# The attention's outputs moved between the scores and the contexts on TensorE

**Profiler page.** One profiled execution on the slowest core, in us unless ns is written; L12 is line 12 of the kernel. 1 busy time (PEld: TensorE's weight loads), 2 busy tenths in 40 slices (PEclk: granted clock), 3 DMA queues, 4 the chain that ended last, 5 costly groups with the idle time before them and its releaser, 6 DMA issues.

```text
span 1089.9 us, 20994 instructions
## 1 busy us (share of the span) xinstructions
PE 892.0 (82%) x6059; PEld 714.4 (66%) x6059; DVE 797.5 (73%) x3228; ACT 678.1 (62%) x1923; POOL 597.1 (55%) x669
## 2 busy tenths in 40 slices
PE   3231259999979999999999999999999615999991
PEld 3121147777757888888778887787877514777771
DVE  6888738888847666667776677767777766888883
ACT  7221147777756877777777777677776304777771
POOL 1256625666665444454456754576756751666554
PEclk9655569999989999999999999999999856999996
DMA  9914726777645000000004000000000002777764
GB/s 325 353 43 143 286 77 228 239 243 261 206 142 192 2 2 2 2 2 2 1 2 170 17 12 2 2 16 17 11 2 17 26 30 75 239 238 245 265 220 145
DMA packets 58593, 122.67 MB, mean 113 GB/s; under 512 B 8296, under 2 KB 33264, under 8 KB 51568
## 3 DMA queue, kind: packets, MB, share of 16 engines
q1 hardware_dynamic: 47760, 100.38, 27.0%
q0 software_dynamic: 9984, 20.73, 5.6%
q10 hardware_dynamic: 736, 0.22, 0.1%
HBM read 77.67 MB, written 43.63 MB: 111 GB/s over the span
## 4 chain that ended last, share of the span: by engine, by line
PE 69%; DVE 14%; POOL 7%; issue 6%; ACT 2%; DMA 1%; POOLq 0%; DVEq 0%; SPq 0%; ACTq 0%
PE pair L791 9%; PE pair L809 9%; PE pair L843 7%; PE pair L820 7%; PE pair L731 4%; PE pair L732 4%; PE pair L733 4%; PE pair L700 3%; PE pair L702 3%; PE pair L701 3%; PE pair L711 3%; PE pair L712 3%; PE pair L719 3%; POOL pair_out L526 2%; POOL lists L518 2%
## 5 line engine op out<-in xcount | busy, mean ns | idle before, releaser
L573 POOL TENSOR_TENSOR big<-big,row_rec 128x256 f32<-128x256 f32 (+1 forms) x256 | 206.4, 828 | 224.0 <-DVE row_rec L1630 223.6
L1035 ACT ACTIVATE big<-xg_mem,neg_max 128x128 f32<-128x128 f32 (+1 forms) x512 | 226.8, 444 | 138.0 <-DVE neg_max L1571 138.0
L526 POOL DMA_INDIRECT pair_out<-yout_mem,row_i x184 | 189.5, 1030 | 154.7 <-DVE yout_mem L1499 111.0
L1571 DVE CUSTOM_DVE_ANT_0 xg_mem<-pair,later 128x128 f32<-128x128 f32 (+1 forms) x512 | 152.4, 354 | 82.5 <-PE pair L791 82.5
L518 POOL DMA_INDIRECT lists<-rec,pos_i x128 | 129.9, 1015 | 96.0 <-DVE pos_i L1256 61.7
L954 ACT ACTIVATE big<-pair,bias_at 128x512 f32<-128x512 f32 x184 | 126.8, 689 | 72.4 <-PE pair L702 68.4
L1480 DVE TENSOR_TENSOR ring_lo<-big,ring_hi 128x512 fp32r<-128x512 f32 x184 | 127.5, 694 | 53.1 <-ACT ring_hi L959 42.9
L791 PE MATMUL pair<-xg_mem 64*128 64x256 f32 (+1 forms) x1024 | 119.0, 351 | 0.5 <-DVE neg_max L1571 0.5
L791 PEld LDWEIGHTS pair<-xg_mem 64*128 64x128 f32 x1024 | 88.7, 187 | 39.8 <-issue 31.9
L843 PE MATMUL pair<-ident,big 128*128 128x128 f32 x768 | 106.6, 276 | 2.4 <-POOL big L573 2.3
L1035 ACT ACTIVATION_READ_ACCUMULATOR big<-xg_mem,neg_max 128x1 f32 x512 | 95.6, 187 | 0.0
(11 more groups left out here) (268 smaller groups left out, 2006.5 us busy)
## 6 DMA issues: line engine op xcount, KB each, us to landing
wring_mem<-wrec SPq DMA_DIRECT2D x46, 1024.0 KB, 6.9
lists<-empty SPq DMA_DIRECT2D x46, 264.0 KB, 5.1
xg_mem<-lists SPq DMA_DIRECT2D x46, 264.0 KB, 2.8
stage_mem<-pair_out SPq DMA_DIRECT2D x14, 512.0 KB, 7.5
wrec<-wring_mem SPq DMA_DIRECT2D x4, 1024.0 KB, 10.1
wrec<-att_w SPq DMA_DIRECT2D x4, 1024.0 KB, 11.1
pair_out<-yout_mem,row_i POOLq DMA_INDIRECT x184
x_tok<-in_x SPq DMA_DIRECT2D x4, 512.0 KB, 11.0
```

The source lines that it names most:

```text
L526: G.indirect_dma_start(pair_out[:, :], to, yout[n % 2][:, q, :], None).then_inc(y_stored[n % 2], 16)
L573: last = G.tensor_tensor(p_sb[k][:, :, cols], p_sb[k][:, :, cols], r, ALU.mult)
L1035: last = A(p_sb[k][:, j, cols], s_sb[k][:, j, cols], ACT.Exp, bias=neg_max[:, k, j, t:t + 1], scale=-1.0, accum_out=row_sum[:, k, j, t:t + 1])
L1571: last = V.tensor_tensor_reduce(s_sb[k][:, j, cols], s_bank[j][:, cols], later[:, cols], 1.0, 3e38, ALU.add, ALU.min, accum_out=neg_max[:, ...
```

**Timings so far.**

| | before |
|---|---|
| median of 3 runs | 1092.83 us |
| profiled execution | 1091.99 us, span 1089.9 us |
| PE, DVE, ACT, POOL busy | 82%, 73%, 62%, 55% of the span |
| granted TensorE clock, mean | 0.914 (1.00 in the attention) |
| 640 to 680 us: PE, DVE, ACT busy | 39.73, 29.26, 29.74 of 40 us |
| PE on the chain that ended last | 69% |
| L791, L809, L820, L843 on that chain | 9%, 9%, 7%, 7% |

**Reference program.**

```python
x = x + 0.5 * ffn(layernorm(x))    # 8 experts, the top 2 by hyperbolic distance, gelu, weighted sum
x = x + attn(layernorm(x))
x = x + 0.5 * ffn(layernorm(x))

def attn(x):                       # 16 heads of 64
    kv = (x @ w_kv_down) @ w_kv_up
    k, v = kv[..., :1024], kv[..., 1024:]
    q = x @ w_q
    att = softmax(causal(q @ k^T / 8))
    return (att @ v) @ w_out
```

**Modification.** In a slot of the attention PE does the outputs of unit i-1 between the scores (and counts) and the contexts of unit i, with the waits they had. In the second sparse stage the third group's fetch (tiles 16 to 23) waits for the blocks that hold all tokens routed up to tile 28, 21 blocks where it waited for 19; the other groups' numbers are as they were.

```diff
-        GROUP_BLOCKS = [[(TOP * P * (t0 + m) - E) // BLOCK + E for t0, m in gs] for gs in BACK_GROUPS]
+        def begun(f, tile):
+
+            end = min(t0 + m for t0, m in TOKEN_GROUPS[f] if t0 + m >= tile)
+            return (TOP * P * end - E) // BLOCK + E
+
+        GROUP_BLOCKS = [[begun(f, t0 + m) for t0, m in gs] for f, gs in enumerate(BACK_GROUPS)]
...
                 g = counted(i)
                 if g is not None:
                     positions_two(g, i)
+                if live(i - 1):
+                    n, k, b, h = i - 1, (i - 1) % 2, (i - 1) // PAIRS, (i - 1) % PAIRS
+                    pe.wait_ge(ctx_done, n + 1)
+                    if n == 0:
+                        pe.wait_ge(att_loaded[1], 16 * 2)
+                    if h == 0 and b > 0:
+                        pe.wait_ge(x_added, b)
+                    for t in range(QT):
+                        last = T.matmul(o_bank[:, t * P:(t + 1) * P], ctx_sb[k][:, t * P:(t + 1) * P], w_out_sb[:, h, :],
+                                        start=h == 0 and t == 0, stop=h == PAIRS - 1, skip_group_check=True)
+                    last.then_inc(o_mm, 1)
                 if live(i):
                     n, k, b, h = i, i % 2, i // PAIRS, i % PAIRS
                     for sem_pt in pt_done:
...
                     last.then_inc(pv_mm, 1)
-                if live(i - 1):
-                    n, k, b, h = i - 1, (i - 1) % 2, (i - 1) // PAIRS, (i - 1) % PAIRS
-                    pe.wait_ge(ctx_done, n + 1)
...
-                    last.then_inc(o_mm, 1)
                 if live(i + 4):
```

**Estimate beforehand.** TensorE was taken to bound the kernel in the attention. From 1092.8 us, 21 us for the added change of shape less 7 us of shorter waits gave 1107 us, range 1085 to 1116.

**Outcome.** Slower: a run takes 1.4% more time than it did.

The changed kernel takes 1107.79 us (median; 1107.24 to 1108.38), beside 1092.97 us for the kernel before in the same session. The ratio is 1.0135, with a 95% interval of 1.0119 to 1.0151: slower by 14.8 us. The profiled execution has a span of 1105.6 us, 15.7 more than before, at the same mean granted clock of 0.914.

The account below looks back on a forecast made before the run.

Parts of the forecast that it names:

- What bounds the attention: Attention: TensorE bounds the kernel, busy 39 to 40 of every 40 us, a slot's pieces following without a gap.
- The fourth change of shape: Attention slot, outputs between scores and contexts: first projection matmul pays 0.14 to 0.20 us more, 18 to 26 us over all.
- How many slots pay: Attention: the added price of the first projection matmul was charged in 128 slots, 18 to 26 us in all.
- The relief of the waits: TensorE's waits ahead of the contexts, 16.8 us in 22: at most 14 us saved, 7 us counted as an estimate.
- The fetch at the end: Two more blocks waited for ahead of one fetch: nothing counted, as a later fetch waits for all blocks.
- The way to the other side: Projection's weights load while contexts still run: no surcharge, waits shrink by 7 us, to 1086 us; faster given 0.22.

**Why the prediction was right, and which terms were off.**

**What bounds the attention.** The prediction said that TensorE sets the pace there and has no gap in a plain slot. The changed kernel shows the same: from the first scores to the last outputs TensorE is busy for 558.95 of 576.90 us. Before, it was busy for 537.99 of 561.70, which is 38.3 of every 40 us; the "39 to 40" that the prediction named holds for most stretches of its middle, not for all of it.

**The fourth change of shape: the main cause of the loss.** Scores use 64 rows of the array, contexts 64 columns, the rest all of it. The prediction read from the kernel before that work behind a change of shape pays some 0.14 to 0.20 us, and that outputs between scores and contexts make four such changes in a slot instead of three. The first projection matmul went from 0.12 us behind the outputs to 0.32 us behind the contexts, a plain slot from 4.36 to 4.55 us, and TensorE's busy time in the attention rose by 21.0 us with the same instructions, where 18 to 26 were forecast. Each added change cost 0.19 to 0.20 us, the upper end of what was read. The 0.64 us of the outputs and the 0.80 us of the contexts stayed as they were in a plain slot. A kernel with the outputs in their old place, but three projection matmuls between scores and contexts, took 1109.67 us with the surcharge on the first of those three; one with the outputs between two halves of the scores, a fifth change, took 1137.61 us, and the two halves cost 0.20 us more than the whole.

The weight loads show the same 0.20 us. Before, the first projection's load started while the outputs still ran (they end at 656.49 on the chain):

```profile
656.22 0.19 PEld L731 LDWEIGHTS pair<-seq_hl,att_w 128*128 128x128 f32 x1
```

In the changed kernel it starts 0.07 us ahead of the end of the contexts (663.52):

```profile
663.45 0.19 PEld L736 LDWEIGHTS pair<-seq_hl,att_w 128*128 128x128 f32 x1 [0.17 <-issue]
```

What started 0.27 us ahead of its matmul's turn now starts 0.07 ahead, which is 0.20 us less. That the late load makes the surcharge fits these rows, but no run separates the two. The Trainium skill, TensorEngine Tiling (Array Packing), Key Properties, says that a change of the tiling mode, as against a change of tile within a mode, drains TensorE. The traces agree as far as they go: each added change cost 0.19 to 0.20 us here. The draining itself is not seen in them.

**How many slots pay.** The prediction charged all 128. Count for each matmul record only the time by which it moves the end of TensorE's work on. Then the first projection matmul behind the outputs took 0.12 us in 123 slots before, and behind the contexts it took 0.31 to 0.32 us in 124 slots after; its line cost 24.1 us more in all. The outputs cost 1.5 us less by the same count, the contexts 1.3 less, and smaller differences bring the sum to 21.0. A part of that is seen: in a slot with counts for the routing the outputs now follow whole-array work, and they took 0.55 us there instead of 0.64; and a slot in which the contexts no longer wait spends 0.80 us on them instead of 0.87. The rest is not traced. So 21 us, the middle of the forecast, was met to the decimal partly by luck: the slots paid the upper end of the price that was read, and some 3 us that the prediction had not counted came back elsewhere.

**The relief of the waits.** The prediction took 7 of at most 14 us off, since contexts that run later also delay the vector engine; the 7 was an estimate that no row gave. The 14 was too high a limit as well, since more than half of the waits were shorter than the 0.64 us of the outputs, and such a wait can shrink only by its own length. The waits ahead of the contexts fell by 7.8 us, from 16.8 to 9.0. TensorE's idle time in the whole attention fell by 5.8 only, because other waits grew: the transposes waited 3.4 us for the normalized weights of attention from POOL (GpSimd) instead of 2.3, and the last counts 3.4 instead of 2.5. The delay of the vector engine is there as well. Its copy of the contexts waited for them 2.9 us in all before, and now (the group's busy time, mean ns, then the idle time ahead of it and what ended most of that):

```profile
L1587 DVE COPY big<-pair 128x256 f32<-128x256 f32 x128 | 54.3, 424 | 27.9 <-PE pair L825 27.2
```

These 27.2 us lie off the path: TensorE waits less than before all the same.

**The fetch at the end.** The prediction counted nothing for the two more blocks. With that part alone the kernel took 1092.60 us, a ratio of 1.0003 (0.9993 to 1.0013). In the changed kernel the third group's rows come in later, but from the start of the last scattered store's transfer to the end of the span there are 13.2 us (1092.37 to 1105.6), and there were 13.1 before (1076.80 to 1089.9).

**The sum.** Busy time up 21.0, idle time down 5.8: the attention is 15.2 us longer, and the kernel 14.8 us slower. The prediction's 21 less 7 made 14, and 1107 us. The way to the other side that it named, weights that load under the contexts so that no surcharge appears, did not happen: none of the 124 slots had its first projection matmul below 0.31 us.

**Where the expectations were off.** With the outputs ahead of the scores there are three changes of shape again, and 1085 to 1094 us were expected; 1099.36 us were measured. The shapes came out as said (outputs 0.44, first projection 0.31), but the scores then start 0.44 us later, and what DVE, ACT and POOL do with them does too. TensorE waited for the values' copy (29 times, up to 0.17 us each) and for the next sequence's tokens (5.3 us instead of 0.3). With the outputs between the halves of the scores, 1137.61 us against 1125 to 1135 expected, the 0.20 us came out as said, and 29 `values` matmuls took some 4 us more there as well.

**What to carry to other kernels.**

Where matmuls on parts of the array alternate with whole-array ones, count the changes of shape in a round before moving a piece: the price of a piece is in its neighbours, and here one more change per slot cost 21 us to save 6 us of idle time. A wait is better filled with work of the shape that stands on one of its sides, without splitting a run of like shapes (argued from these prices; no run here tried it). Check also what the piece that is pushed back feeds: pushing the scores back by 0.44 us, with the outputs ahead of them, made new waits, while pushing the contexts back by 0.64 us made the waits ahead of them shorter on balance.

**What was not expected of the hardware.**

The surcharge is nearly the same in each direction that was tried: 0.19 to 0.20 us for whole-array work behind 64-column contexts (0.12 to 0.31 or 0.32), 0.19 behind 64-row scores (0.12 to 0.31, with projections between scores and contexts), and 0.20 for returning to 64-row scores behind whole-array work together with the split of the scores (0.85 to 0.63 + 0.42). In the records of single instructions it hardly shows: the output matmuls have a median of 275 ns both before and after, and it is the chain, from start to start, that shows what a matmul costs.
